# Two attention layers on one core: heads packed two to a slot of 32 rows, and layer 1 begun within the feed-forward stage between the layers

### What does this kernel compute?

```python
def _L0_ffn_ref(x, weight, scale):
    out = jnp.einsum('bln,nk->blk', x, weight) * scale
    v_norm = jnp.maximum(jnp.linalg.norm(out, axis=-1, keepdims=True), EPS)
    scaled_norm = sqrt_c * v_norm
    out = out * (jnp.tanh(scaled_norm) / (scaled_norm + EPS))
    max_norm = MAX_NORM_RATIO / sqrt_c
    o_norm = jnp.maximum(jnp.linalg.norm(out, axis=-1, keepdims=True), EPS)
    out = out * jnp.minimum(max_norm / o_norm, 1.0)
...
    x = x + _L0_xattn_ref(_layernorm(x), ctx_2048, ...)   # q, k, v from x; scores, band of 64, softmax,
                                                          # heads, w_out, relu * ctx, w_ct
    x = x + _L0_ffn_ref(_layernorm(x), L0_ffn_weight, L0_ffn_scale)
    x = x + _L1_xattn_ref(_layernorm(x), ctx_2048, ...)   # q from x, k and v from ctx; rotary; softmax; Wo
    x = x + _L1_ffn_ref(_layernorm(x), ...)
    return x
```

### What was edited?

Two heads of the values product (head j of an even group of four and head j of the group behind it) share one slot: the columns of V are laid out so that the odd group writes 9 rows further down, and both accumulate into the same 512 columns of PSUM. One copy by ScalarE and four transposes then carry a whole pair, and VectorE normalises it by one reciprocal and one multiplication. The rows of the output weights are permuted to match (not shown). In ff0, whose loop is now written out, the norm factors of the first six pairs are found from step 8 on and those pairs are updated in steps 12 to 17; iterations -3 and -2 of layer 1 are issued between ff0's steps (from step 22 on); ff0's buffers move from xn, q_rest, k_rest and normed to probs. The factors of the other 26 pairs are found in iteration -1, and their updates stand in iterations 0 and 1 (five each) and 2 to 9 (two each). ScalarE and VectorE have iterations up to 11 written out.

```diff
+FIRST_CHUNK, SECOND_CHUNK = 6, 16
 SCORE_BANKS = 3
 AHEAD = 3
+V_STEP = 4 * 32 + HD + 1
...
-    "A": [("q", AHEAD), ("heads1", -1), ("v", 2), ("max0", 1), ("heads0", 0)],
+    "A": [("q", AHEAD), ("heads", -1), ("v", 2), ("max0", 1)],
...
-        V = sb("V", [P, RING, 2, HPP, 32])
+        V = sb("V", [P, RING, 2 * 4 * V_STEP])
...
-        ff0_xT = [xn[:, 0, :], xn[:, 1, :], xn[:, 2, :], normed[:, 0, :, :].rearrange("p a b -> p (a b)")]
-        ff0_xn = [q_rest[:, 0, :], q_rest[:, 1, :], q_rest[:, 2, :], k_rest[:, 0, :]]
-        junk = k_rest[:, 1:3, :]
+        ff0_xT = [probs[:, n // 2, n % 2 * T:(n % 2 + 1) * T] for n in range(FF0_RING)]
+        ff0_xn = [probs[:, 2 + n // 2, n % 2 * T:(n % 2 + 1) * T] for n in range(FF0_RING)]
+        junk = probs[:, 4, :].rearrange("p (a t) -> p a t", a=2)
...
-        def ff0_steps(e, step, tail, norm=None):
-
-
-            for n in range(2 * FF0_RING):
-                if n in tail:
-                    tail[n]()
+        def ff0_steps(step, between):
+
+
+            for n in range(PAIRS + max(FF0_LAG)):
+                between(n)
...
-                if g % 2 == 0:
-                    wait_some(e, s["heads_out"], num(pair) * 2 + g // 2)
+                if g == 0:
+                    wait_some(e, s["heads_out"], num(pair))
                 dst = pv_bank
                 for blk in range(2):
                     for j in range(4):
                         head = 4 * g + j
-                        first = (g % 2) * T + start(blk)
+                        first = (g // 2) * T + start(blk)
+                        column = (blk * 4 + g) * V_STEP + 32 * j - (g % 2) * (HD + 1)
                         last = nc.tensor.matmul(dst[32 * j:32 * j + 32, first:first + win],
-                                                V[:, pair[1], blk, head, :],
+                                                V[:, pair[1], column:column + 32],
                                                 probs[:, head % 8, blk * win:(blk + 1) * win],
-                                                start=(blk == 0), stop=(blk == 1), skip_group_check=True)
+                                                start=(g % 2 == 0 and blk == 0), stop=(g % 2 == 1 and blk == 1),
+                                                skip_group_check=True)
...
-            def turn_heads(pair, half):
-
-                if not active(pair):
-                    return
-                wait_bank(e, s, l, "A", f"heads{half}", pair)
-                e.wait_ge(s["heads_out"], num(pair) * 2 + half + 1)
+            def turn_heads(pair):
+
+                if not active(pair):
+                    return
+                wait_bank(e, s, l, "A", "heads", pair)
+                e.wait_ge(s["heads_out"], num(pair) + 1)
                 for blk in range(2):
-                    for g in range(2):
-                        last = nc.tensor.transpose(job_bank["A"][:, (blk * 2 + g) * P:(blk * 2 + g + 1) * P],
-                                                   heads_sb[:, half, g * T + blk * P:g * T + (blk + 1) * P],
+                    for seq in range(2):
+                        last = nc.tensor.transpose(job_bank["A"][:, (2 * blk + seq) * P:(2 * blk + seq + 1) * P],
+                                                   heads_sb[:, seq * T + blk * P:seq * T + (blk + 1) * P],
                                                    ident[:, :])
                 last.then_inc(s["A_filled"], 1)
...
-                    if h == 14:
-                        turn_heads(r, 0)
...
+            iteration, run, next_tail = tensor_attention(e, 1)
+
+            def between(n):
+                if n in tail:
+                    tail[n]()
+                if n == 22:
+                    iteration(*early(-3))
+                if n == 27:
+                    iteration(*early(-2, range(0, 6)))
+                if n == 34:
+                    iteration(*early(-2, range(6, HPP)))
+
+            ff0_steps(ff0, between)
             e.wait_ge(f_keep, PAIRS)
-            tail = tensor_attention(e, 1)
+            run(-1)
+            tail = next_tail
...
-            def heads_out(pair, half):
-                if not active(pair):
-                    return
-                e.wait_ge(s["pv_done"], num(pair) * 4 + 2 * half + 2)
-                wait_job(e, s, l, "A", f"heads{half}", at(pair, -1), "filled")
-                nc.scalar.activation(heads_sb[:, half, :], pv_bank[:, :],
+            def heads_out(pair):
+                if not active(pair):
+                    return
+                e.wait_ge(s["pv_done"], num(pair) * 4 + 4)
+                wait_job(e, s, l, "A", "heads", at(pair, -1), "filled")
+                nc.scalar.activation(heads_sb[:, :], pv_bank[:, :],
                                      ACT.Copy).then_inc(s["heads_out"], 1)
...
-            ff0_steps(e, ff0, tail, norm)
-            e.wait_ge(f_sq, PAIRS)
-            nc.scalar.activation(tmp[:, 0, :], sumsq[:, :], ACT.Sqrt).then_inc(f_root, 1)
-            e.wait_ge(f_norm, 1)
-            nc.scalar.activation(tmp[:, 2, :], tmp[:, 1, :], ACT.Tanh).then_inc(f_tanh, 1)
-            e.wait_ge(ln_var, 5)
-            scalar_sqrt(0, EARLY)
-            tail = scalar_attention(e, 1, scalar_edges)
...
+            def root(chunk, first, end):
+                e.wait_ge(f_sq, end)
+                nc.scalar.activation(tmp[:, 0, first:end], sumsq[:, first:end], ACT.Sqrt).then_inc(f_root, 1)
+
+            def tanh(chunk, first, end):
+                e.wait_ge(f_norm, chunk + 1)
+                nc.scalar.activation(tmp[:, 2, first:end], tmp[:, 1, first:end], ACT.Tanh).then_inc(f_tanh, 1)
+
+            iteration, run, next_tail = scalar_attention(e, 1, scalar_edges)
+
+            def between(n):
+                if n in tail:
+                    tail[n]()
+                if n == 8:
+                    root(0, 0, FIRST_CHUNK)
+                if n == 10:
+                    tanh(0, 0, FIRST_CHUNK)
+                if n == 19:
+                    e.wait_ge(ln_var, 4)
+                    scalar_sqrt(0, FIRST_CHUNK)
+                if n == 23:
+                    iteration(*early(-3, range(0, 6)))
+                if n == 27:
+                    iteration(*early(-3, range(6, HPP)))
+                if n == 28:
+                    e.wait_ge(ln_var, 5)
+                    scalar_sqrt(TAIL_NORM, PAIRS)
+                    iteration(*early(-2, range(0, 6)))
+                if n == 35:
+                    iteration(*early(-2, range(6, HPP)))
+
+            ff0_steps(ff0, between)
+            root(1, FIRST_CHUNK, PAIRS)
+            tanh(1, FIRST_CHUNK, PAIRS)
+            run(-1, loop_from=4)
+            tail = next_tail
...
-        def ff0_update(e, part):
-
-            pairs = range(part * EARLY, (part + 1) * EARLY)
-            for n in pairs:
-                nc.vector.scalar_tensor_tensor(out=X[:, n, :], in0=ff[:, n, :], scalar=gain[:, n:n + 1],
-                                               in1=X[:, n, :], op0=ALU.mult, op1=ALU.add).then_inc(f_upd, 1)
-            for n in pairs:
-                e.wait_ge(f_upd, n + 1)
-                vector_stats(e, n)
+        def ff0_update(e, n):
+
+            nc.vector.scalar_tensor_tensor(out=X[:, n, :], in0=ff[:, n, :], scalar=gain[:, n:n + 1],
+                                           in1=X[:, n, :], op0=ALU.mult, op1=ALU.add).then_inc(f_upd, 1)
+            e.wait_ge(f_upd, n + 1)
+            vector_stats(e, n, ff_vec)
...
+        def vector_within(e, n, h):
+
+
+            if n == -1 and h == 2:
+                gain_norm(e, 1, FIRST_CHUNK, PAIRS)
+            if n == -1 and h == 6:
+                gain_clip(e, 1, FIRST_CHUNK, PAIRS)
+            if n in (0, 1) and h % 3 == 1 and h < 15:
+                ff0_update(e, FIRST_CHUNK + 5 * n + h // 3)
+            if n == 1 and h == 15:
+                vector_var(e, FIRST_CHUNK, SECOND_CHUNK, ff_vec, SECOND_CHUNK + NORM_STEPS)
+            if n == 2 and h == 1:
+                vector_rstd(e, 6, FIRST_CHUNK, SECOND_CHUNK)
+            if 2 <= n < 10 and h in (3, 11):
+                ff0_update(e, SECOND_CHUNK + 2 * (n - 2) + h // 8)
+            if n == 9 and h == 15:
+                vector_var(e, SECOND_CHUNK, PAIRS, ff_vec, PAIRS + 2 * NORM_STEPS)
+            if n == 10 and h == 1:
+                vector_rstd(e, 7, SECOND_CHUNK, PAIRS)
...
-            part = n + AHEAD + 1
-            if part < PAIRS // EARLY:
-                ff0_update(e, part)
-            if n == 0:
-                vector_norm(e, 6, EARLY, PAIRS, ln_vec, 2 * PAIRS + 3 * NORM_STEPS)
...
-            def normalise(pair, half):
-
-                if not active(pair):
-                    return
-                wait_job(e, s, l, "A", f"heads{half}", pair, "filled")
-                turned = job_bank["A"][:, :].rearrange("p (n c) -> p n c", c=32)
-                nc.vector.reciprocal(rcp[:, half, :], turned[:, :, HD]).then_inc(s["rcp_done"], 1)
```

(135 more changed lines are left out.)

85 lines of the change are left out of this document (33 added, 52 removed).

### What does the profiler show before the change?

How to read it: one execution, slowest core, us unless ns; L and a number is a source line. 1 busy time by engine, 2 the same in 40 slices (tenths; PEclk the granted TensorE clock), 3 DMA queues, 4 the chain that set the end, 5 groups by cost and what they waited for, 6 DMA issues and landing times.

```text
span 1384.6 us, 37665 instructions
## 1 busy us (share of the span) xinstructions
PE 1285.5 (93%) x11228; PEld 886.1 (64%) x11228; DVE 946.3 (68%) x2163; ACT 873.5 (63%) x1908; POOL 712.9 (51%) x1297
## 2 busy tenths in 40 slices
PE   5999999999999998844999999999999989999998
PEld 3677777777777775732566666666666655666775
DVE  6887878788877875569788888888888852111110
ACT  2566666766666766542888888888888873222211
POOL 4577777777777865015556556655655501110000
PEclk9999999999999998975999999999999999999999
DMA  7554444444444440004344444444444400000000
GB/s 201 114 129 103 108 110 113 107 104 108 110 99 117 98 94 7 12 0 106 80 103 110 93 100 106 101 96 99 108 98 96 99 20 0 27 19 15 15 15 31
DMA packets 90483, 113.32 MB, mean 82 GB/s; under 512 B 13971, under 2 KB 80275, under 8 KB 82739
## 3 DMA queue, kind: packets, MB, share of 16 engines
q1 hardware_dynamic: 89216, 111.25, 34.5%
q10 hardware_dynamic: 1206, 1.29, 0.3%
HBM read 18.66 MB, written 4.19 MB: 17 GB/s over the span
## 4 chain that ended last, share of the span: by engine, by line
PE 62%; POOL 12%; issue 11%; DVE 8%; DMA 3%; ACT 2%; POOLq 1%; DVEq 1%; SPq 0%; ACTq 0%
PE bank L477 10%; PE bank L438 9%; PE bank L665 8%; PE bank L656 8%; PE bank L454 8%; PE bank L436 5%; PE bank L488 4%; PE bank L519 3%; DVE row_max L1029 3%; POOL rot L1227 2%; PE bank L627 2%; POOL Qp L1216 2%; PE bank L508 1%; POOL k_rest L1232 1%; POOL q_rest L1232 1%
## 5 line engine op out<-in xcount | busy, mean ns | idle before, releaser
L1029 DVE TENSOR_REDUCE row_max<-bank 128x2 f32<-128x384 f32 (+1 forms) x1024 | 598.7, 617 | 113.9 <-PE bank L438 112.2
L701 ACT ACTIVATE probs<-bank 128x384 f32<-128x384 f32 (+1 forms) x1024 | 534.8, 543 | 163.2 <-PE bank L454 156.5
L438 PE MATMUL bank<-Ks,Qs 96*128 96x192 bf16 (+1 forms) x2048 | 372.0, 264 | 12.6 <-DMA Ks<-Ks 8.5
L454 PE MATMUL bank<-Qs,Ks 128*128 128x192 bf16 (+1 forms) x2048 | 367.3, 261 | 11.6 <-ACT probs L701 11.1
L1245 POOL TENSOR_SCALAR_AFFINE_SELECT probs<-probs 128x256 f32<-128x256 f32 (+1 forms) x512 | 260.8, 533 | 126.8 <-ACT probs L701 107.9
L438 PEld LDWEIGHTS bank<-Ks,Qs 96*128 96x128 bf16 x2048 | 189.4, 99 | 122.2 <-issue 37.7
L477 PE MATMUL bank<-probs,V 128*32 128x192 f32 (+1 forms) x4096 | 249.8, 362 | 4.6 <-POOL probs L1245 3.3
L454 PEld LDWEIGHTS bank<-Qs,Ks 128*128 128x128 bf16 x2048 | 188.7, 98 | 38.6 <-ACT probs L701 23.2
L436 PE MATMUL bank<-band,ident 128*128 128x384 bf16 x512 | 169.2, 330 | 6.0 <-DMA Ks<-Ks 5.5
L477 PEld LDWEIGHTS bank<-probs,V 128*32 128x32 f32 x4096 | 107.7, 110 | 84.0 <-issue 43.3
L1182 DVE TENSOR_TENSOR X<-bank,X 128x256 f32 (+1 forms) x32 | 13.6, 425 | 185.6 <-PE bank L665 185.6
(11 more groups left out here) (123 smaller groups left out, 1699.1 us busy)
## 6 DMA issues: line engine op xcount, KB each, us to landing
Ks<-Ks SPq DMA_DIRECT2D x64, 576.0 KB
Qs<-Qs SPq DMA_DIRECT2D x128, 192.0 KB
Qs<-Qp SPq DMA_DIRECT2D x192, 64.0 KB
Ks<-Kp SPq DMA_DIRECT2D x192, 64.0 KB
side<-in_ctx SPq DMA_DIRECT2D x64, 128.0 KB, 2.0
X<-in_x SPq DMA_DIRECT2D x4, 1024.0 KB, 14.3
out<-X SPq DMA_DIRECT2D x8, 512.0 KB, 3.0
Qs<-max_rows SPq DMA_DIRECT2D x128, 12.0 KB
```

The source lines that it names most:

```text
L438: last = nc.tensor.matmul(dst[:, blk * win:(blk + 1) * win], Qs[0:SHIFT_ROW, pair[1], h, blk * P:(blk + 1) * P], Ks[0:SHIFT_ROW, pair[1], ...
L454: last = nc.tensor.matmul(dst[:, blk * win:(blk + 1) * win], Ks[:, pair[1], h, blk * P:(blk + 1) * P], Qs[:, pair[1], h, start(blk):start( ...
L701: nc.scalar.activation(probs[:, h % 8, 0:2 * win], exp_bank[h % 2][:, 0:2 * win], ACT.Exp, scale=SCALE).then_inc(s["exped"], 1)
L1029: nc.vector.tensor_reduce(row_max[:, pair[1], h, :], bank_of(pair, h)[:, 0:2 * win].rearrange("p (b k) -> p b k", b=2), AX.X, ALU.max).the ...
```

### How long did it take before?

| what | before |
|---|---|
| median of 3 executions, us | 1382.29 (1381.11 to 1383.46) |
| profiled execution, us | 1386.45 |
| its span, us | 1384.6 |
| PE busy, share of the span | 93% |
| VectorE / ScalarE / GpSimd busy | 68% / 63% / 51% |
| TensorE's granted clock, 600 to 620 us / 620 to 640 us | 0.63 / 0.50 of full speed |
| PE busy in 600 to 620 us / 620 to 640 us | 6.13 us / 4.98 us |

### What happened to the run time?

The kernel now needs 1.7% less time.

The changed kernel took 1358.78 us (median of 4, 1357.11 to 1361.72) against 1382.88 us before (1381.11 to 1383.66): ratio 0.983, 95% interval 0.981 to 0.985, 24.1 us faster. The profiled executions differ by 1384.6 - 1356.8 = 27.8 us of span, as the profiled one of the kernel before took 1386.45 us and was the longest of its executions.

A forecast was written before the change was run, and what follows sets the result against it. The prediction took TensorE to set the pace in both attention stretches. Its terms summed as 1382 - 28 - 26 - 5 + 6 = 1329 us; it said 1331 us, between 1317 and 1350 us.

The forecast's parts named there:

- packed heads: Both attention stretches: 256 transposes fewer at 0.11 us each take 28 us off the path, at most 39.
- start of layer 1 beside ff0, net: Between the layers: 34 us go by preparing pair 0 beside ff0, which lengthens by about 8 us; net 26 us.
- block of updates gone from the first pairs: Layer 1's start: the block of updates at 650 us, 5.5 us, goes; counted as 5 us in the sum.
- late updates: Layer 1: 26 updates, five in each of two pairs, two in each of eight, give back some 6 us.
- that TensorE sets the pace in layer 1 too: Layer 1 attention: TensorE, busy 410.03 of 420 us, bounds it, with VectorE at 86% and ScalarE at 85%.
- just under the pace: Layer 1's eight pairs with two more updates: VectorE at 14.6 us stays below a new pace near 14.8 us.
- the forecast's 2 us each: Layer 1's two pairs with five more updates: VectorE at 16.8 us against 14.8 us loses some 2 us per pair.
- the direction: Whole kernel: faster with chance 0.96, within 0.2% 0.02, slower 0.02.
- the 0.11 us of a transpose: TensorE in attention: two float32 transposes of the same size advance the chain by 0.22 us, 0.11 us each.
- The strongest way to a slower end: Packing yields nothing, late updates cost 19 us, ScalarE held for GpSimd stretches ff0 by 20 us: 1387 us; slower 0.02.

### Why was the prediction wrong?

The kernel became faster, as forecast, but by 24.1 us where the forecast's sum had 53 us (1331 us told, 1317 to 1350 us as its range, 1358.8 us measured). The main cause of the measured gain is the packing of two heads into one slot: put alone into the kernel before, it made it 18.8 us faster (1380.5 to 1361.7 us). The rest is the early start of layer 1, which won about 21 us, less the spread updates, which gave about 14 us back; put into the kernel before without the packing, the two together made it 7.6 us faster (1380.5 to 1372.9 us). The terms, in us:

```
term                                       forecast   measured
packed heads                                 -28        -18.8  (packing alone)
start of layer 1 beside ff0, net             -26        -14.0  (last maximum of layer 0 to first of layer 1: 97.4 -> 83.4)
block of updates gone from the first pairs    -5         -6.9  (first maximum to pair 3: 51.7, with the late updates left out 44.7)
late updates                                  +6        +13.9  (pair 0 to pair 12: 193.3, with the late updates left out 179.4)
sum                                          -53        -25.8
```

The first measured term is a difference of medians, the others are read from one trace each; their sum is 1.7 us from the 24.1 us between the medians and 2.0 us from the 27.8 us between the profiled executions. The miss has three parts of like size: 9 us in the packing, 12 us in the start of layer 1 and 8 us in the late updates.

**Packing, the step that failed: that TensorE sets the pace in layer 1 too, so that each removed transpose counts in full.** The forecast let the four transposes that go count with 0.44 us in every pair of both layers. The size of the transposes was right: the four stood in TensorE's timeline for 0.43 us. With the packing alone layer 0 gave 0.36 us a pair (15.91 to 15.55), but layer 1 gave 0.18 us (15.22 to 15.04). A busy share of TensorE of 97.6% had been read as "TensorE is the limit", while ScalarE stood at 85% and takes its exponentials out of only two banks of PSUM. Where the transposes had been, three heads now follow each other every 0.44 us, ScalarE makes an exponential every 0.49 us, and TensorE waits 0.19 us for a bank. Taking half of VectorE's work on the maxima away moved the packed pair by 0.07 us only; shortening the exponentials by a quarter on top moved it by 0.46 us, and the packing was then worth 0.30 us a pair. The starts on TensorE account for the rest of the 0.43 us: 0.09 us were still waited for the bank at that place, and 0.05 us ahead of the transposes of the row maxima.

**Start of layer 1, two terms mis-sized.** The forecast let all 34 us between the last square of ff0 (the feed-forward between the layers) and the first scores of layer 1 go, and put 8 us on ff0. ff0 got 13.9 us longer (43.0 to 56.9 us from its first product to its last square). With the two iterations moved behind it, it took 48.1 us. So about 5.1 us belong to the first six pairs' factors and updates, which the sum had no term for beyond the table loads, and about 8.8 us to the two iterations, near the 8 us that were put down for all; either may be 2 us off, as ff0 differs by that much between kernels that have it alike. And 7.0 us stayed between the last square and the first maximum, because ScalarE rounded pair 0's parts at 592.5 us although GpSimd had both rotated at 587.5 us (586.78 + 0.72):

```profile
586.78 0.72 POOL L1327 TENSOR_TENSOR k_rest<-rot 128x256 f32<-128x256 f32 x1
```

With that rounding two steps of ff0's loop earlier the first maximum of layer 1 came 3.6 us behind the last square, and the kernel was 27.3 us faster than the one before and not 24.1 us, a gain of 3.2 us (5.6 us between the two medians as they stand, from different comparisons).

**Late updates, the step that failed: that two updates more keep a pair "just under the pace".** The forecast added busy times, 13.1 + 1.5 = 14.6 us of VectorE against 14.8 us. VectorE, whose row maxima and normalised heads TensorE waits for within the pair, did not fill to 99%: those pairs took 15.6 us, with VectorE busy for 92%, and 15.0 us without the updates. TensorE started 0.30 us later at the transposes of the normalised heads and 0.23 us later at those of the row maxima. Such a pair took 15.6 us without the packing as well, so here the packing's gain was lost too. Nor had the sum a term for the two square roots of the late normalisations in layer 1: ScalarE leaves the exponentials' table for 2.8 us each time, and the second alone cost 3.9 us in its pair (18.9 against 15.0 us; 2.4 to 3.8 us in three other kernels). The first pairs, with five updates each, cost 3.7 us up to pair 3, the first square root among them, near the forecast's 2 us each. All in all the late updates cost about 14 us (13.9 us in the traces, 13.2 us by the gains over the kernel before) and not 6.

ScalarE's detour agrees in its first part with the Trainium skill, "ScalarE: Activation LUTs", section "What ACT_TABLE_LOAD costs", which gives about 1283 ns for a load: each took 1.28 us here. The same section adds a drain of about 1380 ns to every switch; in this trace the activation behind a load starts 0.02 us after its end, and the two-way detour takes 2.8 us in all, so the measurement decides for the smaller price.

What held: the direction, the 0.11 us of a transpose, the gain in layer 0 within 0.08 us a pair, and that the first pairs of layer 1 are relieved. The strongest way to a slower end was in part what happened: ff0 grew by 13.9 us where it had 20 us, and the late updates cost about 14 us where it had 19 us. But the packing kept 18.8 us where it had nothing, and in ff0 the trace shows TensorE waiting for VectorE's normalised rows (11.5 us from 547 to 603 us, 4.3 us before), and no wait of ScalarE for GpSimd's rotated sums.

### What carries over to other kernels?

When work is taken from the engine that seems to set the pace, look at the very place it stood: if an engine that works with it is at 85% and hands over through two buffers, the removed work may have been covering that engine's time (here 0.19 of 0.43 us came back on the spot). Before spreading work onto an engine, count on more than its busy time: here VectorE at 86% hardly held the pair and at 92% it cost 0.6 us. Put the square root's table change where no exponentials are wanted. Overlapping a start-up is worth what its longest chain allows: place each hand-over at the moment when its input is ready, as two steps of one loop were worth 3 to 6 us here.

### What did the runs show of the hardware?

In the kernel with the packing alone, halving the elements that each row maximum reads took 46 us of 173 off VectorE in 205 us of layer 1 (173.47 to 127.08 us) and moved the pair by 0.07 us. Shortening the exponentials on top moved it by 0.46 us. So an engine that is busy for 85% may hold next to nothing, while another at 83% (ScalarE, 170.96 us there) holds the pace.

A short idle stretch of TensorE in ff0 was followed by a slower clock. Windows of the changed kernel (length, then busy us of PE, PEld, DVE, ACT and POOL; the clock is the third number from the right):

```profile
584.00:587.00 3.00, 0.16 (x1) 0.17 (x2) 2.29 (x5) 1.86 (x6) 2.40 (x4) 1.00 0.00 0
588.00:590.00 2.00, 2.00 (x7) 1.64 (x6) 1.05 (x3) 0.81 (x3) 0.00 (x0) 0.50 0.00 0
592.00:594.00 2.00, 1.93 (x10) 1.33 (x9) 0.15 (x1) 1.50 (x6) 1.03 (x2) 1.00 0.00 0
```

TensorE stood still for 3.1 us up to 586.8 us, while ScalarE turned pair 0's rows and VectorE, which was to normalise the next rows for ff0, waited for them. The granted clock then fell to half, that is 1.2 GHz, although TensorE was busy again, and a pair's four product instructions took 1.71 us instead of 0.86 us, until it was back at full clock by 592 us. The Trainium skill, "TensorE: Matmul & The Clock Gate", section "What's actually happening", has the same two levels and says that they follow how busy TensorE has recently been; by that rule the fall behind the 3.1 us agrees. A stretch of idleness alone doesn't foretell it: in the kernel before TensorE stood still in ff0 for 2.8 us up to 595.9 us, and the clock stayed at full. The fall is part of the 8.8 us that the two iterations cost ff0, and by what was measured a small one: with the rounding two steps earlier the clock stayed at full from 578 to 602 us, and ff0 took 55.8 us and not 56.9 us.
